# Splitting the opening phase of a decoder layer anew between ACT, VectorE and GpSimd

### What is the reference?

```python
# x: (4, 256, 512); ctx: (4, 64, 512); all float32
k = ctx @ k_proj_w.T                 # 8 key heads of 128
v = ctx @ v_proj_w.T
k = rmsnorm(k, k_norm_w)
...
qkv = x @ qkv_w + qkv_b              # 512 x 1536
q, k, v = split(qkv)                 # 32 heads of 16, then rope on q and k
x = layernorm(x + attn(q, k, v) @ out_w + out_b)
x = layernorm(x + cross_attention(x, ctx))
x = layernorm(x + base(x) + routed_lora(x))
```

### What was edited?

- The first load of the keys' weights is issued in four quarters with a semaphore each, the constants' loads are reordered among the slices of the weights.
- ACT makes the high parts of the four key and value loads, a quarter at a time, of the first two tiles of x and of the second and third slice of the weights; it also copies the values out of PSUM. VectorE makes the low parts of the same loads and slices, and the high part of the first slice.
- GpSimd subtracts the first slice, in four parts, and the first two tiles of x.
- TensorE multiplies both row tiles of a key load pass by pass. The turns of the keys stand behind the third product of the first tile and behind the first product of the second tile, in banks 6 and 7 in place of 4 and 5.
- ACT writes the constant rows of both parities before it copies the turned keys out.

```diff
@@ loads @@
-            for n in range(4):
+            for k in range(KC):
+                sp.dma_start(kvraw[:, 0, k], wkT[0][:, k]).then_inc(d_kv0[k], 16)
+            for n in range(1, 4):
                 sp.dma_start(kvraw[:, n], (wkT, wvT)[n // 2][n % 2]).then_inc(d_kv[n], 16)
...
@@ GpSimd @@
...
+            key_rstd(0)
+            key_rstd(1)
+            pool.wait_ge(d_w[0], 16)
+            pool.wait_ge(w0_hi, 1)
+            for k in range(KC):
+                minus(ws[:, 0, 0, k], ws[:, 1, 0, k], wraw[:, 0, k]).then_inc(w0_lo, 1)
             for s in range(2):
                 pool.wait_ge(d_x[s], 16)
                 pool.wait_ge(x_hi, s + 1)
                 minus(xs[:, s, 0], xs[:, s, 1], xraw[:, s]).then_inc(x_lo, 1)
-            pool.wait_ge(w_lo, 2)
-            w_low(2)
+            key_rstd(2)
+            key_rstd(3)
...
@@ ACT @@
...
+            def kv_high(n):
+
+                for k in range(KC):
+                    if n == 0:
+                        act.wait_ge(d_kv0[k], 16)
+                    elif k == 0:
+                        act.wait_ge(d_kv[n], 16)
+                        if n >= 2:
+                            act.wait_ge(k_mm, 2 * n - 2)
+                    copy(kvs[:, n % 2, 0, k], kvraw[:, n, k]).then_inc(kv_hi, 1)
...
+            def first_x_high(s):
+                act.wait_ge(d_x[s], 16)
+                copy(xs[:, s, 0], xraw[:, s]).then_inc(x_hi, 1)
+
+            def w_high(n):
+                act.wait_ge(d_w[n], 16)
+                copy(ws[:, 0, n], wraw[:, n]).then_inc(w_hi, 1)
+
+            def keys_out(u):
+
                 act.wait_ge(k_tr, u + 1)
                 n, t = u // 2, u % 2
-                nc.scalar.activation(KTx[:, 4 * n:4 * n + 4, t * P:(t + 1) * P], heads(ps[:, 4 + u % 2, :], 4),
+                nc.scalar.activation(KTx[:, 4 * n:4 * n + 4, t * P:(t + 1) * P], heads(ps[:, 6 + u % 2, :], 4),
                                      ACT.Copy, scale=wqk[:, 0:1]).then_inc(k_done, 1)
 
+            def value_out(v):
+                act.wait_ge(v_mm, v + 1)
+                copy(VTx[:, 2 * v:2 * v + 2], heads(ps[:, 6 + v % 2, :], 2)).then_inc(v_done, 1)
+
+            kv_high(0)
+            kv_high(1)
+            kv_high(2)
+            key_squares(0)
+            key_squares(1)
+            kv_high(3)
+            first_x_high(0)
+            value_out(0)
+            first_x_high(1)
+            w_high(1)
+            value_out(1)
+            key_squares(2)
+            key_squares(3)
+            value_out(2)
+            w_high(2)
+            value_out(3)
...
+            const_rows(0)
+            const_rows(1)
+            for u in range(4):
+                keys_out(u)
+            x_high(2)
...
@@ VectorE @@
...
+            def w_low(n):
+                dve.wait_ge(w_hi, n)
                 dve.wait_ge(d_w[n], 16)
...
+                tt(ws[:, 1, n], wraw[:, n], ws[:, 0, n].bitcast(F32), ALU.subtract).then_inc(w_lo, 1)
+
+            tt(ctxs[:, 1], ctxraw[:], ctxs[:, 0].bitcast(F32), ALU.subtract).then_inc(ctx_lo, 1)
             kv_low(0)
...
+            kv_low(1)
             kv_low(2)
             key_ms(0)
             key_ms(1)
...
+            dve.wait_ge(d_w[0], 16)
+            high(ws[:, 0, 0], wraw[:, 0]).then_inc(w0_hi, 1)
             kv_low(3)
+            key_scale(0)
+            key_scale(1)
+            w_low(1)
             key_ms(2)
             key_ms(3)
...
+            key_scale(2)
+            key_scale(3)
+            w_low(2)
...
@@ TensorE @@
...
+            def key_products(n):
+
+                for a, b in ((0, 0), (1, 0), (0, 1)):
+                    if a == 1:
+                        pe.wait_ge(ctx_lo, 1)
+                    if b == 1:
+                        pe.wait_ge(kv_lo, KC * (n + 1))
+                    for t in range(2):
+                        for k in range(KC):
+                            if a == b == t == 0:
+                                pe.wait_ge(kv_hi, KC * n + k + 1)
+                            last = mm(ps[:, 2 * n + t, :], ctxs[:, a, k, t * P:(t + 1) * P], kvs[:, n, b, k, :],
+                                      start=a == b and k == 0, stop=b == 1 and k == KC - 1)
+                        if b == 1:
+                            last.then_inc(k_mm, 1)
...
+                    if t == 0 and n == 2:
+                        turn_keys(0)
+                        turn_keys(1)
+                    if t == 1 and n == 0:
+                        turn_keys(2)
+                        turn_keys(3)
                     if n == 1 and 1 <= t < NT - 1:
+                        if t == 1:
+                            pe.wait_ge(k_done, 4)
```

More of the change, by code:

```diff
@@ L151, in decoder_layer @@
         d_out, d_base = sem("d_out"), sem("d_base")
-        d_kv = [sem(f"d_kv{n}") for n in range(4)]
+        d_kv = {n: sem(f"d_kv{n}") for n in range(1, 4)}
+        d_ident = sem("d_ident")
+        d_kv0 = [sem(f"d_kv0_{k}") for k in range(KC)]
         d_w = [sem(f"d_w{n}") for n in range(3)]
@@ L162, in decoder_layer @@
         v_mm, v_done = sem("v_mm"), sem("v_done")
-        w_hi, w_lo, x_hi, x_lo = map(sem, ("w_hi", "w_lo", "x_hi", "x_lo"))
+        w_hi, w_lo, w0_hi, w0_lo = map(sem, ("w_hi", "w_lo", "w0_hi", "w0_lo"))
+        x_hi, x_lo = sem("x_hi"), sem("x_lo")
         qkv_mm, qkv_free, rope_step, rope_done = map(sem, ("qkv_mm", "qkv_free", "rope_step", "rope_done"))
@@ L186, in decoder_layer @@
         o_cent, f_cent, h_cent, neg_bias = map(sem, ("o_cent", "f_cent", "h_cent", "neg_bias"))
-        dve_passed, pool_passed = sem("dve_passed"), sem("pool_passed")
-        NCONST = 8
+        dve_passed = sem("dve_passed")
+        NCONST, NIDENT = 4, 4
         NSTK = 24 * 16
@@ L260, in _, with w_load @@
             sp.dma_start(ctxraw[:], ctxT).then_inc(d_ctx, 16)
-            for n in range(4):
+            for k in range(KC):
+                sp.dma_start(kvraw[:, 0, k], wkT[0][:, k]).then_inc(d_kv0[k], 16)
+            for n in range(1, 4):
                 sp.dma_start(kvraw[:, n], (wkT, wvT)[n // 2][n % 2]).then_inc(d_kv[n], 16)
[L263 to L269, removed]
+            def w_load(n):
                 sp.dma_start(wraw[:, n], wqkv.rearrange("(k p) n -> p k n", p=P)[:, :, n * 512:(n + 1) * 512]
                              ).then_inc(d_w[n], 16)
-                if n == 0:
-                    for s in range(2):
-                        sp.dma_start(xraw[:, s], xT[s]).then_inc(d_x[s], 16)
+            w_load(0)
+            for s in range(2):
+                sp.dma_start(xraw[:, s], xT[s]).then_inc(d_x[s], 16)
+            for dst, src in ((identf[:], ident), (causf[:], causal), (wqn[:], qn), (wkn[:], kn)):
+                sp.dma_start(dst, src).then_inc(d_ident, 16)
+            w_load(1)
+            sp.dma_start(qkvbs[:].rearrange("p a b -> p (a b)"), qkvb.partition_broadcast(P)).then_inc(d_const, 16)
+            w_load(2)
+            for dst, src in ((ropes[:], rope), (maskx[:], mask.rearrange("(c p) k -> p c k", p=P)),
+                             (orders[:], order.partition_broadcast(P))):
+                sp.dma_start(dst, src).then_inc(d_const, 16)
             def x_load(t):
@@ L316, in _ @@
             const_rows(0)
-            sp.wait_ge(w_hi, 3)
-            sp.wait_ge(w_lo, 3)
+            sp.wait_ge(w0_lo, KC)
+            sp.wait_ge(w_lo, 2)
             sp.wait_ge(v_mm, 4)
@@ L396, in _, with key_rstd @@
             pool.wait_ge(consts_ready, 2)
[L398 to L405, removed]
+            def key_rstd(u):
                 pool.wait_ge(k_ms, u + 1)
@@ L658, in _, with key_squares @@
             act.sem_inc(g_sb, 2)
-            for u in range(4):
+            def kv_high(n):
[7 more added lines that the diff above has]
+                    copy(kvs[:, n % 2, 0, k], kvraw[:, n, k]).then_inc(kv_hi, 1)
+            def key_squares(u):
                 act.wait_ge(k_mm, u + 1)
@@ L665, in _ @@
                                          accum_out=small[:, 4 * u + g:4 * u + g + 1]).then_inc(k_sq, 1)
-            act.wait_ge(dve_consts, 1)
-            for u in range(4):
+            def first_x_high(s):
[5 more added lines that the diff above has]
+            def keys_out(u):
                 act.wait_ge(k_tr, u + 1)
                 n, t = u // 2, u % 2
-                nc.scalar.activation(KTx[:, 4 * n:4 * n + 4, t * P:(t + 1) * P], heads(ps[:, 4 + u % 2, :], 4),
+                nc.scalar.activation(KTx[:, 4 * n:4 * n + 4, t * P:(t + 1) * P], heads(ps[:, 6 + u % 2, :], 4),
                                      ACT.Copy, scale=wqk[:, 0:1]).then_inc(k_done, 1)
+            def value_out(v):
[17 more added lines that the diff above has]
+            value_out(3)
             def qk_high(t, a):
@@ L742, in const_rows @@
                                          ).then_inc(crow_done, 1)
-            act.wait_ge(kv_hi, 4)
-            act.wait_ge(kv_lo, 4)
+            act.wait_ge(kv_lo, 4 * KC)
             act.wait_ge(dve_consts, 7)
```

(68 more changed lines are left out.)

### What does the profiler show before the change?

How to read it: one execution, slowest core, us unless ns; L and a number is a source line. 1 busy time by engine, 2 the same in 40 slices (tenths; PEclk the granted TensorE clock), 3 DMA queues, 4 the chain that set the end, 5 groups by cost and what they waited for, 6 DMA issues and landing times.

```text
span 775.0 us, 12764 instructions
## 1 busy us (share of the span) xinstructions
PE 733.5 (95%) x4504; PEld 532.7 (69%) x4504; DVE 499.7 (64%) x832; ACT 424.6 (55%) x792; POOL 354.9 (46%) x339
## 2 busy tenths in 40 slices
PE   5899999999999999969999999999999999987996
PEld 4878874555555677747777777777777777765874
DVE  4997766767777573446656666566665665757746
ACT  2252025777777675535655566464754566654715
POOL 3631112343103352764564755747558466382702
PEclk9999998999999999989999999999999999996999
DMA  8505990081932023121110110301101012000002
GB/s 320 193 4 101 160 166 32 3 139 26 151 89 75 16 58 119 28 63 35 41 54 14 55 50 18 81 14 42 52 27 58 10 27 82 1 1 0 1 1 108
DMA packets 23154, 48.74 MB, mean 63 GB/s; under 512 B 4622, under 2 KB 5390, under 8 KB 22414
## 3 DMA queue, kind: packets, MB, share of 16 engines
q1 hardware_dynamic: 23114, 48.20, 25.5%
HBM read 33.02 MB, written 2.10 MB: 45 GB/s over the span
## 4 chain that ended last, share of the span: by engine, by line
PE 83%; DVE 6%; POOL 5%; ACT 3%; issue 2%; DMA 1%; POOLq 0%; SPq 0%; DVEq 0%; ACTq 0%
PE ps L1569 33%; PE ps L1863 11%; PE ps L1573 8%; PE ps L1852 6%; PE ps L1720 4%; PE ps L1810 4%; PE ps L1704 4%; PE ps L1674 3%; PE ps L1707 3%; PE ps L1677 2%; PE ps L1996 2%; PE ps L1804 2%; POOL small L509 1%; ACT pt L697 1%; POOL prob L515 1%
## 5 line engine op out<-in xcount | busy, mean ns | idle before, releaser
L1569 PE MATMUL ps<-x1T,wqs 128*128 128x512 f32 x768 | 191.3, 398 | 1.4 <-DVE x1T L1253 1.4
L1569 PEld LDWEIGHTS ps<-x1T,wqs 128*128 128x128 f32 x768 | 141.5, 189 | 30.7 <-DVE x1T L1253 1.7
L1199 DVE TENSOR_REDUCE small<-ps 128x4 f32<-128x1024 f32 x64 | 78.0, 1223 | 16.5 <-PE ps L1677 15.2
L818 ACT ACTIVATE sq<-ps 128x512 f32<-128x512 f32 x64 | 38.2, 596 | 90.6 <-PE ps L1569 90.0
L697 ACT ACTIVATE pt<-ps 128x512 f32<-128x512 f32 x128 | 69.5, 595 | 33.0 <-PE ps L1707 32.2
L1569 PE MATMUL ps<-ws,xs 128*128 128x512 f32 x288 | 67.6, 392 | 1.6 <-POOL ws L392 0.8
L509 POOL TENSOR_TENSOR small<-small,mhalf 128x8 f32<-128x8 f32 x32 | 52.6, 1644 | 27.7 <-DVE small L1297 27.7
L1569 PEld LDWEIGHTS ps<-ws,xs 128*128 128x128 f32 x288 | 53.5, 188 | 13.1 <-POOL ws L392 1.2
L1852 PE MATMUL ps<-wxs,vsp 128*128 128x512 f32 x192 | 54.8, 417 | 5.3 <-DVE vwa L1329 3.7
L515 POOL TENSOR_TENSOR prob<-prob,maskx 128x512 f32<-128x512 f32 x32 | 41.3, 1290 | 37.5 <-DVE prob L1303 37.5
L441 POOL COPY vst<-vx 128x128 f32<-128x128 f32 x32 | 9.4, 294 | 106.8 <-PE ps L1720 103.4
(11 more groups left out here) (182 smaller groups left out, 1442.6 us busy)
## 6 DMA issues: line engine op xcount, KB each, us to landing
stk<-cpt SPq DMA_DIRECT2D x96, 128.0 KB, 6.3
wqraw<-in_wqT SPq DMA_DIRECT2D x32, 256.0 KB, 2.6
wxraw<-in_woT SPq DMA_DIRECT2D x32, 256.0 KB, 2.6
wraw<-in_wqkv SPq DMA_DIRECT2D x3, 1024.0 KB, 12.0
kvraw<-in_wkT SPq DMA_DIRECT2D x2, 1024.0 KB, 6.6
kvraw<-in_wvT SPq DMA_DIRECT2D x2, 1024.0 KB, 10.6
xraw<-in_xT SPq DMA_DIRECT2D x8, 256.0 KB, 6.0
xres<-in_x SPq DMA_DIRECT2D x8, 256.0 KB, 2.6
```

The source lines that it names most:

```text
L818: nc.scalar.activation(sq[:, j % 2, sl], ps[:, nh, :], ACT.Square)
L1199: nc.vector.tensor_reduce(heads(top_of(i, c), 2), ps[:, 2 * c:2 * c + 2, :].rearrange("p r (j k) -> p r j k", j=2), AX.X, ALU.max).then_in ...
L1569: last = mm(dst, left(a, k), right(b, k), start=at_ == 0, stop=at_ == len(n) - 1)
```

### How long did it take before?

| | before |
|---|---|
| time, median of 3 runs | 774.45 us (773.95 to 776.78) |
| the profiled execution's own time | 776.78 us |
| its span | 775.0 us |
| TensorE matmul busy | 733.5 us (95%) |
| VectorE busy | 499.7 us (64%) |
| ACT busy | 424.6 us (55%) |
| GpSimd busy | 354.9 us (46%) |
| mean granted TensorE clock | 0.981 of full speed |
| chain that ended last | PE 83%, DVE 6%, POOL 5%, ACT 3% |

### What was expected?

TensorE bounds the kernel nearly everywhere except the changed opening. There 39.4 us of work from near 6 us gives 45.4, plus 1.5 for waits 47 instead of 54.32, a gain of about 7.3: 767.2 us, range 763.5 to 771.5.

### Did it help?

Change in run time: -0.59%.

| | before | after |
|---|---|---|
| time, median of 15 runs each | 777.56 us (773.95 to 781.69) | 773.01 us (769.36 to 775.04) |
| ratio | | 0.9941, 95% interval 0.9926 to 0.9956 |
| the profiled execution's own time, and its span | 776.78, 775.0 us | 775.04, 773.3 us |
| mean granted TensorE clock of that execution | 0.981 | 0.979 |
| start of the third product of x's second tile | 54.95 us | 52.47 us |

A forecast was written before the change was run, and what follows sets the result against it.

The forecast's parts named there:

- The main cause of the gain: Opening, after the values: GpSimd's subtractions hold VectorE's cast of x and the third product; the change removes both holds.
- The fear that ACT would fall behind: Opening: in-order ACT delays keys' copies or third weight slice over 7 us more than counted; time near 778 us, slower 0.04.
- the 4.50 and 4.60 us: Opening: VectorE's cast of x held 4.50 us, the third product another 4.60 us, both by GpSimd subtractions.
- With quarters it can start near 6 us: Kernel start: TensorE begins near 6 us, a little ahead of the first whole load at 6.81.
- The sum: Opening up to 54.32 us: TensorE work of 39.4 us, start near 6, 1.5 for waits, so 47; gain about 7.3 us.
- the key products: 11.3 us for 48: Opening: 48 key matmuls take 11.3 us, at the rate of 8.47 us for 36.
- The forecast for the end of the opening: The point formerly at 54.32 us comes at 47: 45.4 without a wait, plus 1.5 us.
- the 1.5 us allowed: Opening: 1.5 us added for waits on the key products' casts and the third weight slice.
- turns shorter than summed: Opening: sixteen transposes of the keys on TensorE, about 2.3 us in all.
- that GpSimd does not hold VectorE's subtractions: Opening: VectorE subtracts the second and third weight slice, an operation that GpSimd does not seem to hold.
- That the rest of the kernel follows TensorE: After the opening: the rest of the kernel follows TensorE and should keep the gain of about 7.3 us.

### Why the prediction fell short

The prediction was 767.2 us, with 771.5 as its upper bound, and a gain of 7.3 us. Measured were 773.01 us and a gain of 4.5 us, 0.59% (0.44 to 0.74%). Of the 5.8 us between forecast and measurement 3.1 are the starting value: 774.45 us came from three runs, and 15 runs of the kernel before have a median of 777.56. The other 2.7 are gain that did not come. From 774.45 the range stood for a gain of 3 to 11 us, and the gain as such lies in it. That it does is partly luck, since the end of the opening moved by 2.5 us where 7.3 were forecast.

**The main cause of the gain was named rightly.** Two subtractions on GpSimd used to hold TensorE, one by stretching VectorE's cast of x to 4.81 us where the same cast takes 0.42 alone, one by ending late itself. Moving just those two pieces of work in the old kernel, the casts to ACT and the last subtraction to VectorE, brought the end of the opening, the third product of the second tile of x, from 54.95 to 52.06 us, and the time to 774.04 us, 0.997 of before (0.9948 to 0.9991). The whole change brings the point to 52.47. The fear that ACT would fall behind did not come true: behind the start TensorE never waits for it in the new opening.

**What the holds could give was less than the 4.50 and 4.60 us at which the chain of waits lists them.** TensorE's own waits of the old kernel between the value products and that point are these (us in total, times, longest):

```profile
PE ps L1573 <- ACT KTx L670: 1.5, 1, 1.5
PE ps L1569 <- POOL ws L392: 0.8, 1, 0.8
PE ps L1569 <- ACT KTx L670: 0.8, 1, 0.8
PE ps L1573 <- DVE knat L1076: 0.4, 1, 0.4
```

They sum to 3.5 us, and for the last subtraction TensorE itself waited only 0.8, because it had other products to work on meanwhile. The rest of the forecast 7.3 had to come from an earlier start and a faster rate of the key products, and there the forecast failed.

**The step that failed is the start: "With quarters it can start near 6 us".** The sum let TensorE start near 6 us because the first load of the keys' weights came in four quarters. Four loads of 256 KB in place of one of 1 MB did not bring the weights earlier. ACT cast the first quarter at 6.36 us, and the last at 9.69, while the old kernel had the whole at 6.81; TensorE's steady work began at 10.37. In the first 12 us the loads moved 3.36 MB instead of 4.13. With the first load made whole again in the changed kernel, and nothing else, the casts ran from 6.78, the key products from 7.56, and the opening ended at 50.65 us, 1.8 us earlier. The quarters thus cost 1.8 us, and even the whole load let TensorE begin at 7.56 and not near 6. By the sum's terms the value products should have ended near 29 us (6 + 11.3 + 11.67, waits left out); they ended at 35.72, against 34.23 in the old kernel. Why the fourth quarter lands late was not tried; by 9.6 us the loads had moved 2.34 MB, more than the 0.5 MB of the context and the four quarters' 1 MB, so others ran beside it.

**The second term that was sized wrongly is the key products: 11.3 us for 48.** The sum took the rate of 36 later matmuls, 0.235 us each. The first ones are half as fast: 12 took 5.5 us in the old kernel and 11 took 5.1 in the new one, against 0.24 us each later on. The old kernel's timeline had shown it before anything was run. With the first load whole the 48 took 14.28 us; with idle matmuls ahead of them, and quarters, they took 11.66, and the opening ended at 49.66. The views by stretch print a granted clock of 1.00 (2.4 GHz) here, but that is no reading. The trace's record of the granted clock begins, with 1.00, only at 14.63 us in the old kernel and at 16.48 in the new one, and where there is no record the views print 1.00. Up to that moment, to within one matmul, the key matmuls start 0.43 us apart, and from it on 0.23, in both kernels. With the idle matmuls ahead of the key products it begins at 6.48. The Trainium skill, on the page TensorE: Matmul & The Clock Gate, Part 1, says of the clock that "the default state is throttled, and activity releases the throttle". These traces agree, though the level before the record's first entry is not in them.

**With both corrected the sum nearly closes.** The forecast for the end of the opening was 47 us, and 47.8 with the turns of 0.8 that stand ahead of the third product. The changed kernel with a whole first load and idle matmuls came to 48.43. The start and the slow rate are 4.0 of the 4.7 us that were missed there. That only 0.6 is left is partly luck: the key products still began at 7.61 us and not near 6, which waits below the 1.5 us allowed (0.22 and 0.39) and turns shorter than summed (0.8 us for eight, not 1.15) largely made up for.

**A step that was wrong and cost little: that GpSimd does not hold VectorE's subtractions.** The prediction gave VectorE the subtractions of the second and third weight slice as an operation that GpSimd does not seem to hold. VectorE's and GpSimd's timelines of the changed kernel:

```profile
19.12 2.50 DVE L1130 TENSOR_TENSOR kvs<-kvraw,kvs 128x512 fp32r<-128x512 f32 x4 [3.69 <-ACT kvs L649]
...
24.94 4.70 DVE L1130 TENSOR_TENSOR kvs<-kvraw,kvs 128x512 fp32r<-128x512 f32 x4
...
30.76 3.43 DVE L1136 TENSOR_TENSOR ws<-wraw,ws 128x2048 fp32r<-128x2048 f32 x1
...
39.19 2.28 DVE L1136 TENSOR_TENSOR ws<-wraw,ws 128x2048 fp32r<-128x2048 f32 x1
```

```profile
25.86 6.18 POOL L401 TENSOR_TENSOR ws<-wraw,ws 128x512 fp32r<-128x512 f32 x4
```

Four quarters are subtracted in 2.50 us alone and in 4.70 beside GpSimd's subtraction of the first weight slice. The second slice takes 3.43 us beside GpSimd's subtractions, the third 2.28 alone. TensorE's third value product waits 0.21 us for the subtraction of 4.70. The Trainium skill, page SBUF — State Buffer, section Who interferes with whom, has this rule: a VectorE instruction with two SBUF inputs contends with a GpSimd instruction that reads SBUF. The trace agrees, 4.70 against 2.50 us. In the old trace VectorE's subtractions of weights, 2.29 us each, never met a large one of GpSimd's; what did run beside one at its usual pace was the scaling of the keys (2.47 us for four), which reads PSUM.

**The balance of the opening**, from the ends of the value products (34.23 us before, 35.72 after; 34.15 with the two holds alone) to the third product of the second tile: 20.72 us before, 17.91 with the holds freed (-2.8), 16.75 with the whole change (another -1.2; the waits of 0.49 and 0.78 for the keys' copies are gone with the moved turns). Ahead of it the new opening is 1.5 us later. -2.8 - 1.2 + 1.5 gives the -2.5 us by which the point moved.

**From the point to the time, part stays open.** That the rest of the kernel follows TensorE holds as far as the self-attention: from the point to its first score matmul it is 56.5 us before and 56.8 after. The means of the runs differ by more than the point does: 776.83 us (14 runs of the kernel before) and 772.67 (15 of the changed one), 4.2 us. The mean granted clocks of these runs are 0.9805 and 0.9820. Over the 54 runs of six kernels (these two, and the changed or the old kernel with the edits named above) one thousandth of clock goes with 0.53 us within a kernel, so 0.8 us of the 4.2 goes with the clock. About 0.9 us is left that the two profiled executions don't show; the changed kernel's is the slowest of its 15 runs.

The same slope sets all kernels to one clock, an estimate from those 54 runs. It takes a run's clock as given, not as something that the kernel changes. Against the old kernel it gives a gain of 2.2 us (plus or minus 0.6, at 95%) for the two holds alone, 3.4 (0.5) for the whole change, 4.6 (0.7) for the change with the first load whole, 4.6 (0.8) with the idle matmuls, and 5.6 (0.7) with both. Taking the late and the slow start out of the change is thus worth 2.2 us (0.7) of the 4.0 by which its opening gets shorter; the medians as they stand (773.01 and 771.31) differ by less than the runs' spread. Why the whole change returns 1.1 us more than the two holds, with an opening that ends 0.4 later, stays open.

In the one profiled execution with whole first load and idle matmuls the lost part can be followed. Its first score matmul starts 6.5 us earlier than in the old kernel (104.86 against 111.40). At 0.50 of the clock for 17.1 us at the start of the attention, against 6.8 in the old kernel, it loses 3.4 of them (its output projection is at 270.09 where the old one is at 273.24), and a wait of 1.4 us for ACT at 293 us, which the old kernel does not have, takes most of the rest: its time, 774.88 us, is only 1.9 below the old kernel's profiled 776.78. Whether an earlier start causes such dips was not tried.

### What carries over to other kernels?

A sum for an opening must use the rate that the opening itself shows: the same matmul took 0.46 us at the start and 0.24 later, in one trace. What a removed hold can give is what the bottleneck itself waits, here 3.5 us in all, and not the length of the operation that holds it. A forecast of an absolute time also stands on its starting value: three runs of the old kernel lay 3.1 us below the median of fifteen. Cutting a load so that work can start early pays only if the pieces land early; look at the landing of the last piece, which was cast at 9.7 us here, where the whole load was cast at 6.8. And when a hold between two engines is removed, ask which of the moved operations meets the same partner again: VectorE's work that read PSUM ran freely beside GpSimd's subtraction, and its subtraction with both inputs in SBUF was held.

### What was not expected of the hardware?

- One load of 1 MB was cast from 6.81 us; as four loads of 256 KB its last part was cast at 9.69 and, in a second trace, 9.65 us.
- Four of VectorE's subtractions with both inputs in SBUF took 4.70 us instead of 2.50 beside a GpSimd subtraction.
- The key matmuls started 0.43 us apart up to the first entry of the granted clock's record (at 14.63 us before, 16.48 after) and 0.23 from there on; with idle matmuls ahead of them the entry came at 6.48.
- TensorE's granted clock fell to 0.50 at the start of the self-attention, after a stretch in which it was busy for 2.98 of 4 us, for 10.2 and 17.1 us in two traces; between single runs of one kernel the mean granted clock varied from 0.979 to 0.987 and the time from 775.04 to 769.36 us.
